# Left-over embedding rows copied by DMA instead of spread by matmuls, and the second group of a recommender tower reordered

## The chip, the core and the metric

The kernel runs on one core of a Trainium2 chip. Its time is device microseconds (us) of one execution. The core has four compute engines: TensorE (PE in the profile, PEld for its weight loads), VectorE (DVE), ScalarE (ACT) and GpSimd (POOL). SyncE (SP) only issues DMAs. Each engine takes its own instructions in order and waits on semaphores for the others. SP and ACT issue ordinary DMAs, each into a queue of its own, and POOL issues the indirect ones; all queues are served by the same 16 DMA engines. This kernel is written by hand, engine by engine: no scheduler moves anything.

## The reference, cut to what matters

Sixteen embedding rows per example are looked up, crossed with `r_x0` by one large product and sum, and the result goes through three dense layers.

```python
e = jnp.stack([tbl_0[ids[:, 0]], ..., tbl_15[ids[:, 15]]], axis=1)      # (2048, 16, 16)
A = jnp.repeat(x0, 16, axis=1)                                          # x0 is (2048, 39, 16)
Bm = jnp.repeat(xl, 39, axis=2).reshape(b, 16 * 39, 16)                 # xl is e
z = jnp.einsum('bnh,bnd,nk,khd,kd->bkh', A, Bm, alpha, w, hv[..., 0])
h = jnp.concatenate([z.reshape(2048, 256), dense_ctx], axis=1)
h = jnp.maximum(h @ W_top1 + b_top1, 0.0)                               # 272 -> 512
h = jnp.maximum(h @ W_top2 + b_top2, 0.0)                               # 512 -> 256
y = h @ W_top3                                                          # 256 -> 1
```

`Bm` repeats each of the 256 embedding values of an example (16 tables x 16 columns) 39 times and reads the row off in 16s. So a value i meets the field `first_f(i)` of `x0`, and for 38 of the 256 values the run of 39 crosses into the next field `last_f(i)`. Those 38 are the left-over rows.

## The kernel before

**Tiling.** The batch of 2048 is taken in eight groups of 256 (`GROUPS`, `GB`) and four quarters of 512 (`QUARTERS`, `QB`). The 256 embedding values lie on two tiles of 128 partitions: the outer tile holds eight of the nine small tables, the inner tile the seven gathered tables and the last small one.

**Small tables** are looked up by matmul, a quarter at a time, in 11 steps (`STEPS`, `look_up`, TensorE). Their operand is a one-hot of the low seven bits of the id, made on ScalarE (`make_onehots`: a `distance` and then the `onehot`, in two parts; `make_onehots(0, 0)` alone is on VectorE). VectorE masks each step's result by the high bits (`take_rows`), and `fold_outer` adds the steps into the outer bank. A look-up may not start until VectorE has taken the rows of the step two before it. Steps 0 to 5 of the next quarter are done in an odd slot and steps 6 to 10 in an even one (`STEPS_OF`), between the work of the groups.

**Gathered tables** come by 14 indirect DMAs per group on POOL (`e_all`, L419), 112 in all. After the 28 of the first two groups, POOL runs `split_dense` (L397 to L411), which waits for those gathers and for `dense_in` (five DMAs: four of `dense_t`, one of `w1d`), and only then goes on to group 2. `place_inner(g)` (L736) transposes the gathered rows into the inner bank; on TensorE it opens group g and waits for the group's gathers.

**Product and sum.** ScalarE copies the banks (`copy_outer`, `copy_inner`) to `e_outer` and `e_inner`. VectorE multiplies `x0` in place by the value of each partition (`multiply(g, tile, a)`, four units of 128x2048 per group; it reads the banks but waits for the copies). TensorE sums each unit with the coefficients (`contract`). Six buffers `xm` hold the units, so unit u+6 is loaded once unit u is contracted.

**Left-over rows.** `spread_left(g)` on TensorE (L746, L748) puts the 38 values on 76 partitions by two matmuls of `e_outer` and `e_inner` with 0/1 matrices; VectorE's `multiply_left(g)` (L631) multiplies them into `xl`, and `contract_left(g)` adds them to `z`.

**Dense layers.** `layer1(m)` waits for `dense_split` and `mlp_in` (the loads of `w1z` and `w2`) the first time, and for `z_sb` each time. ScalarE's `relu1`, `relu2`, `copy_z` and `copy_y` stand between the layers. `layer3(g-1)` closes group g.

**Order around the change.** In the kernel before, ScalarE issues the loads of `dense_t`, `w1d`, `w1z` and `w2`, does `copy_outer(0)`, makes the one-hots of the second quarter's first part (`make_onehots(1, 0)`, which waits for `lows`), and then does `copy_inner(0)`.

## Time and profile before

| what | value |
|---|---|
| median of 3 runs | 197.69 us (196.46 to 198.21) |
| the profiled execution | 198.73 us, of which its span 196.9 us |
| TensorE busy | 162.9 us, 83% of the span |
| VectorE busy | 132.3 us, 67% |
| GpSimd busy | 119.5 us, 61% |
| ScalarE busy | 63.6 us, 32% |
| moved by DMA | 48.23 MB, mean 245 GB/s |

Times inside the execution are counted from the start of the span. The profiled execution has 1.8 us outside its span and lies 1.0 us above the median. A busy share is a mean over stages with different limits, so the stages are read apart: the start up to about 83 us, the steady part, and the last two groups, which have no look-ups beside them.

### The profile page before, as it was taken

The numbers are of one execution on the slowest core, as the hardware profiler recorded it, in microseconds if no ns is written. First come the engines' busy times: TensorE is split into PE (matmuls) and PEld (weight loads), VectorE is DVE, ScalarE is ACT, GpSimd is POOL, SyncE is SP. The second block draws the span as 40 slices with busy tenths as digits, with TensorE's granted clock in tenths as the row PEclk, the third lists the DMA queues.
The fourth block names the chain that finished last, engine by engine and source line by source line (L and its number), as shares of the span: only waits on it lengthen the run. The fifth ranks groups of instructions, "written<-read, shape, count | busy, mean of one in ns | idle before, by whom it ended". The sixth has DMA issues, their size and how long they took to land.

```text
span 196.9 us, 3309 instructions
## 1 busy us (share of the span) xinstructions
PE 162.9 (83%) x1338; PEld 103.2 (52%) x1338; DVE 132.3 (67%) x110; ACT 63.6 (32%) x109; POOL 119.5 (61%) x126
## 2 busy tenths in 40 slices
PE   0999751003999599999999999999999999999883
PEld 0762210001546345784767478655856677667661
DVE  4688876003889985599959595995995599491000
ACT  3209610049411731328125712723201320320222
POOL 8777777708977777777777777777777730000000
PEclk9999996555899979999999999999999999999999
DMA  4599999999699819995999799899929978800000
GB/s 132 148 213 398 379 162 174 191 335 385 225 398 329 308 20 361 298 388 137 419 256 370 253 342 291 295 338 281 377 54 420 258 294 298 263 5 0 0 0 2
DMA packets 14681, 48.23 MB, mean 245 GB/s; under 512 B 3436, under 2 KB 7292, under 8 KB 9868
## 3 DMA queue, kind: packets, MB, share of 16 engines
q1 hardware_dynamic: 9580, 45.19, 69.5%
q10 hardware_dynamic: 1504, 1.93, 4.2%
q0 software_dynamic: 3584, 0.92, 3.6%
q8 instruction: 10, 0.16, 0.4%
q14 instruction: 3, 0.02, 0.0%
HBM read 47.99 MB, written 0.05 MB: 244 GB/s over the span
## 4 chain that ended last, share of the span: by engine, by line
PE 67%; DMA 14%; DVE 11%; issue 4%; ACT 3%; DVEq 0%
PE bank L798 15%; PE bank L759 15%; DMA lows<-low_d 13%; PE bank L790 12%; PE bank L712 6%; PE bank L769 4%; DVE xm L625 3%; PE bank L723 3%; DVE masked L612 2%; PE bank L706 2%; PE bank L783 2%; PE bank L746 2%; PE bank L748 2%; PE bank L691 1%; PE bank L726 1%
## 5 line engine op out<-in xcount | busy, mean ns | idle before, releaser
L419 POOL DMA_INDIRECT e_all<-tbl,idg_sb x112 | 106.3, 949 | 34.0 <-issue 33.7
L625 DVE TENSOR_TENSOR xm<-xm,bank 128x2048 f32<-128x2048 f32 x32 | 72.0, 2281 | 36.1 <-ACT e_inner L475 28.3
L798 PE MATMUL bank<-h_sb,w_sb 128*128 128x256 f32 x128 | 29.8, 386 | 0.7 <-ACT h_sb L487 0.7
L790 PE MATMUL bank<-z_sb,w1z_sb 128*128 128x256 f32 x128 | 28.9, 379 | 0.0
L712 PE MATMUL bank<-onehot,parts 128*128 128x512 f32 x72 | 26.1, 470 | 2.9 <-DVE masked L612 2.5
L798 PEld LDWEIGHTS bank<-h_sb,w_sb 128*128 128x128 f32 x128 | 23.7, 190 | 6.8 <-issue 2.9
L790 PEld LDWEIGHTS bank<-z_sb,w1z_sb 128*128 128x128 f32 x128 | 23.8, 190 | 2.9
L612 DVE SCALAR_TENSOR_TENSOR masked<-highs,const,bank 128x512 f32<-128x512 uint8 x32 | 22.8, 738 | 1.8 <-PE bank L712 1.8
L447 ACT ACTIVATE distance<-lows,const 128x1024 f16<-128x1024 uint8 (+1 forms) x14 | 16.5, 1230 | 21.9 <-DMA lows<-low_d 21.9
L712 PEld LDWEIGHTS bank<-onehot,parts 128*128 128x128 f32 x72 | 12.8, 204 | 14.5 <-DVE masked L612 9.9
L487 ACT ACTIVATE h_sb<-bank 128x512 f32<-128x512 f32 x16 | 9.6, 597 | 32.1 <-PE bank L790 32.1
L495 ACT ACTIVATE h_sb<-bank,const 128x256 f32<-128x256 f32 x16 | 6.7, 470 | 39.3 <-PE bank L798 39.3
L631 DVE TENSOR_TENSOR xl<-xl,bank 76x2048 f32<-76x2048 f32 x8 | 18.2, 2279 | 0.7 <-PE bank L748 0.7
L746 PE MATMUL bank<-e_outer,const 128*76 128x256 f32 x16 | 5.8, 446 | 14.7 <-ACT e_inner L475 14.7
L759 PE MATMUL bank<-xm,coef_g 128*32 128x256 f32 x256 | 16.8, 383 | 0.0
L759 PE MATMUL bank<-xm,coef_o 128*32 128x256 f32 x256 | 16.3, 398 | 0.0
L453 ACT ACTIVATE onehot<-distance 128x1024 fp32r<-128x1024 f16 (+1 forms) x14 | 15.2, 1135 | 0.0
L691 PE MATMUL bank<-wh_sb,range_sb 16*128 16x256 f32 x18 | 8.0, 638 | 5.1 <-DVE wh_sb L551 5.1
L759 PEld LDWEIGHTS bank<-xm,coef_o 128*32 128x32 f32 x256 | 7.8, 114 | 8.2 <-issue 2.9
L759 PEld LDWEIGHTS bank<-xm,coef_g 128*32 128x32 f32 x256 | 7.3, 109 | 8.5 <-issue 5.2
L746 PEld LDWEIGHTS bank<-e_outer,const 128*76 128x76 f32 x16 | 2.6, 168 | 16.1 <-ACT e_inner L475 15.1
L691 PEld LDWEIGHTS bank<-wh_sb,range_sb 16*128 16x128 f32 x18 | 5.8, 330 | 6.7 <-DVE wh_sb L551 5.1
(55 smaller groups left out, 127.5 us busy)
## 6 DMA issues: line engine op xcount, KB each, us to landing
xm<-x_main SPq DMA_DIRECT2D x32, 1024.0 KB, 8.6
xl<-x_left SPq DMA_DIRECT2D x8, 640.0 KB
e_all<-tbl,idg_sb POOLq DMA_INDIRECT x112
lows<-low_d SPq DMA_DIRECT2D x4, 320.0 KB, 10.3
highs<-high_d SPq DMA_DIRECT2D x4, 320.0 KB
lows<-low_d SPq DMA_DIRECT2D x4, 256.0 KB, 9.9
highs<-high_d SPq DMA_DIRECT2D x4, 256.0 KB, 9.5
xm<-small_tables SPq DMA_DIRECT2D x3, 192.0 KB, 2.5
```

The lines of the kernel that those rows point to most:

```text
L419: pool.indirect_dma_start(out=e_all[:, t, n * D:(n + 1) * D], out_offset=None, in_=tables[s], in_offset=bass.IndirectOffsetOnAxis(ap=idg_s ...
L447: act.activation(distance[:, first - start:first - start + count, :], lows[:, first:first + count, :], ACT.Abs, bias=minus_low_row).then_i ...
L453: act.activation(onehot[:, first:first + count, :], distance[:, first - start:first - start + count, :], ACT.Relu, scale=-1.0, bias=1.0).t ...
L612: dve.scalar_tensor_tensor(out[0:n], digits[0:n], rows[0:n], ps[0:n, :], ALU.is_equal, ALU.mult).then_inc(masked_ready, 1)
L625: dve.tensor_tensor(x, x, value.unsqueeze(1).broadcast_to([P, 8, GB]), ALU.mult).then_inc(product_ready, 1)
L631: dve.tensor_tensor(x, x, left_ps[0:LROWS, 0:GB].unsqueeze(1).broadcast_to([LROWS, LU, GB]), ALU.mult).then_inc(left_ready, 1)
L691: last = pe.matmul(out, range_sb[:, (3 * t + s) * P:(3 * t + s + 1) * P], wh_sb[:, :], start=(s != 1), stop=True, skip_group_check=True)
L712: last = pe.matmul(ps[:, :], parts[:, c, what * P:(what + 1) * P], onehot[:, what, :], start=(c == 0), stop=(c == PARTS - 1))
L746: pe.matmul(left_ps[0:LROWS, 0:GB], spread_o[:, 0:LROWS], e_outer[:, g // 2 % 2, g % 2 * GB:(g % 2 + 1) * GB], start=True, stop=False)
L759: last = pe.matmul(z_ps[32 * c:32 * c + 32, a * GB:(a + 1) * GB], coef[:, 8 * a + 2 * c + r, :], xm[:, u % RING, 2 * c + r, :], start=(til ...
L790: last = pe.matmul(h1_ps[i][:, a * GB:(a + 1) * GB], w1z_sb[:, k, cols], z_sb[:, k, :], start=False, stop=(k == 1), skip_group_check=True)
L798: last = pe.matmul(h2_ps[:, a * GB:(a + 1) * GB], w2_sb[:, c, a * P:(a + 1) * P], h1_sb[:, c, :], start=(a == 0 and c == 0), stop=(c == N1 ...
```

## The change

1. The two matmuls of `spread_left` go, with their matrices in `const` and their bank. ScalarE issues DMAs instead, from `e_outer` (three per quarter, `spread_outer`) and `e_inner` (three per group, `spread_inner`) to a new tile `e_left`. So that a DMA can pick the rows at a step of 16 partitions, the columns of each table are put in an order with the crossing ones first (`COLUMNS`), and the gathered tables are reordered. `multiply_left` reads `e_left` in SBUF where it read a bank in PSUM.
2. On ScalarE `copy_inner(0)` now stands ahead of `make_onehots(1, 0)`, and the loads of `w1d`, `w1z` and `w2` stand behind the left-over copies of group 0.
3. The look-ups of the second quarter all stand in group 1. Group 0 is contracted whole before the first of them, and in group 1 VectorE takes the rows of two steps ahead of each multiply.

```diff
-GATHERED = [0, 4, 5, 6, 7, 10, 13]
+GATHERED = [0, 5, 7, 10, 4, 6, 13]
...
+def crossing(s):
+    return [d for d in range(D) if last_f(s * D + d) != first_f(s * D + d)]
+COLUMNS = [crossing(s) + [d for d in range(D) if d not in crossing(s)] for s in range(S)]
+TILES = [OUTER, GATHERED + [LOOKED_UP[LAST]]]
+LEFT = [(0, 0, 0), (0, 1, 0), (1, 0, 0), (1, 1, 0), (1, 2, 4), (0, 2, 6)]
...
+        e_left = sb("e_left", [P, 4, GB])
...
                 if q >= 2:
-                    act.wait_ge(left_spread, 2 * (q - 1))
+                    act.wait_ge(outer_left[q % 2], 48 * (q // 2))
                 act.activation(e_outer[:, q % 2, :], outer_ps[:, :], ACT.Copy).then_inc(outer_copied, 1)
+
+            def spread_outer(q):
+
+                act.wait_ge(outer_copied, q + 1)
+                if q >= 2:
+                    act.wait_ge(left_ready, 2 * q - 2)
+                for b, (t, j, n) in enumerate(LEFT):
+                    if t == 0:
+                        rows = e_outer[16 * n + j:P:16, q % 2, :].unsqueeze(1).broadcast_to([8 - n, HH, QB])
+                        act.dma_start(e_left[LEFT_AT[b]:LEFT_AT[b] + (8 - n) * HH, 2 * q % 4:2 * q % 4 + 2, :].rearrange("p g b -> p (g b)"),
+                                      rows).then_inc(outer_left[q % 2], 16)
+
+            def spread_inner(g):
+
+                act.wait_ge(inner_copied, g + 1)
+                if g >= 4:
+                    act.wait_ge(left_ready, g - 3)
+                for b, (t, j, n) in enumerate(LEFT):
+                    if t == 1:
+                        rows = e_inner[16 * n + j:P:16, g % 2, :].unsqueeze(1).broadcast_to([8 - n, HH, GB])
+                        act.dma_start(e_left[LEFT_AT[b]:LEFT_AT[b] + (8 - n) * HH, g % 4, :], rows).then_inc(inner_left[g % 2], 16)
 
             def copy_inner(g):
                 act.wait_ge(transposed, g + 1)
                 if g >= 2:
-                    act.wait_ge(left_spread, g - 1)
+                    act.wait_ge(inner_left[g % 2], 48 * (g // 2))
                 act.activation(e_inner[:, g % 2, :], inner_ps[:, g % 2 * GB:(g % 2 + 1) * GB], ACT.Copy).then_inc(inner_copied, 1)
 
             def copy_z(g):
@@ -505,13 +546,16 @@
             act.wait_ge(ones_ready, 1)
             for i in range(4):
                 act.dma_start(dense_raw[32 * i:32 * i + 16, :], dense_t).then_inc(dense_in, 16)
-            act.dma_start(w1d_raw[:, :], w1d).then_inc(dense_in, 16)
-            act.dma_start(w1z_sb[:, :, :], w1z.rearrange("(a p) n -> p a n", p=P)).then_inc(mlp_in, 16)
-            act.dma_start(w2_sb[:, :, :], w2.rearrange("(a p) n -> p a n", p=P)).then_inc(mlp_in, 16)
             copy_outer(0)
-            make_onehots(1, 0)
+            spread_outer(0)
             for g in range(GROUPS):
                 copy_inner(g)
+                spread_inner(g)
+                if g == 0:
+                    act.dma_start(w1d_raw[:, :], w1d).then_inc(dense_in, 16)
+                    act.dma_start(w1z_sb[:, :, :], w1z.rearrange("(a p) n -> p a n", p=P)).then_inc(mlp_in, 16)
+                    act.dma_start(w2_sb[:, :, :], w2.rearrange("(a p) n -> p a n", p=P)).then_inc(mlp_in, 16)
+                    make_onehots(1, 0)
                 if g > 0:
                     relu1(g - 1, 0)
                     relu1(g - 1, 1)
@@ -520,6 +564,7 @@
                     make_onehots(q, (g + 1) % 2)
                 if g % 2 == 1 and g < GROUPS - 1:
                     copy_outer(g // 2 + 1)
+                    spread_outer(g // 2 + 1)
...
             def multiply_left(g):
                 dve.wait_ge(xl_in[g % 2], 16 * (g // 2 + 1))
-                dve.wait_ge(left_spread, g + 1)
+                dve.wait_ge(outer_left[g // 2 % 2], 48 * (g // 4 + 1))
+                dve.wait_ge(inner_left[g % 2], 48 * (g // 2 + 1))
                 x = xl[0:LROWS, g % 2, :, :]
-                dve.tensor_tensor(x, x, left_ps[0:LROWS, 0:GB].unsqueeze(1).broadcast_to([LROWS, LU, GB]),
+                dve.tensor_tensor(x, x, e_left[0:LROWS, g % 4, :].unsqueeze(1).broadcast_to([LROWS, LU, GB]),
                                   ALU.mult).then_inc(left_ready, 1)
 
             multiply_weights()
@@ -650,14 +696,17 @@
             multiply(0, 0, 1)
             multiply(0, 1, 0)
             multiply(0, 1, 1)
-            take_rows(1, 0)
-            take_rows(1, 1)
             multiply_left(0)
-            for j in range(2, 6):
+            for n, (tile, a) in enumerate(((0, 0), (0, 1), (1, 0), (1, 1))):
+                take_rows(1, 2 * n)
+                take_rows(1, 2 * n + 1)
+                multiply(1, tile, a)
+            for j in range(8, NSTEP):
                 take_rows(1, j)
-            multiply(1, 0, 0)
-            multiply(1, 0, 1)
-            for g in range(1, GROUPS):
+            multiply_left(1)
+            multiply(2, 0, 0)
+            multiply(2, 0, 1)
+            for g in range(2, GROUPS):
                 q = g // 2 + 1
...
-            def spread_left(g):
-                pe.wait_ge(inner_copied, g + 1)
-                if g >= 1:
-                    pe.wait_ge(left_ready, g)
-                else:
-                    pe.wait_ge(left_done, 1)
-                pe.matmul(left_ps[0:LROWS, 0:GB], spread_o[:, 0:LROWS], e_outer[:, g // 2 % 2, g % 2 * GB:(g % 2 + 1) * GB],
-                          start=True, stop=False)
-                pe.matmul(left_ps[0:LROWS, 0:GB], spread_g[:, 0:LROWS], e_inner[:, g % 2, :],
-                          start=False, stop=True).then_inc(left_spread, 1)
-
             def contract(g, tile, a):
                 u = main_unit(g, tile, a)
+                if u == 0:
+                    pe.wait_ge(left_done, 1)
                 if u == 2:
                     pe.wait_ge(coef_done, 4)
                 pe.wait_ge(product_ready, u + 1)
@@ -819,19 +859,31 @@
             pe.wait_ge(coef_done, 2)
             fold_outer(0)
             place_inner(0)
-            spread_left(0)
-            contract(0, 0, 0)
-            contract(0, 0, 1)
+            for tile, a in ((0, 0), (0, 1), (1, 0), (1, 1)):
+                contract(0, tile, a)
+            contract_left(0)
             look_up(1, 0)
             look_up(1, 1)
-            contract(0, 1, 0)
-            contract(0, 1, 1)
+            place_inner(1)
             look_up(1, 2)
             look_up(1, 3)
-            contract_left(0)
+            layer1(0)
             look_up(1, 4)
             look_up(1, 5)
-            for g in range(1, GROUPS):
+            contract(1, 0, 0)
+            contract(1, 0, 1)
+            look_up(1, 6)
+            look_up(1, 7)
+            contract(1, 1, 0)
+            look_up(1, 8)
+            look_up(1, 9)
+            layer2(0)
+            look_up(1, 10)
+            contract(1, 1, 1)
+            fold_outer(1)
+            contract_left(1)
+            layer3(0)
+            for g in range(2, GROUPS):
                 q = g // 2 + 1
                 first, end = STEPS_OF[g % 2]
                 more = q < QUARTERS
@@ -843,7 +895,6 @@
                 if more:
                     look_up(q, first + 2)
                     look_up(q, first + 3)
-                spread_left(g)```

On TensorE, from the first `place_inner` to the first `layer1` (L736/L785 is `place_inner`, L746 and L748 `spread_left`, L759/L799 `contract`, L706 and L712/L755 and L761 `look_up`, L769/L809 `contract_left`, L783 and L790/L823 and L830 `layer1`). Before:

```order
L736 MATMUL bank<-const,e_all 112x128 x2
L746 MATMUL bank<-e_outer,const 76x256
L748 MATMUL bank<-e_inner,const 76x256
L759 MATMUL bank<-xm,coef_o 32x256 x16
L712 MATMUL bank<-onehot,parts 128x512 x4
L759 MATMUL bank<-xm,coef_g 32x256 x16
L712 MATMUL bank<-onehot,parts 128x512 x4
L769 MATMUL bank<-xl,coef_l 32x256 x8
L706 MATMUL bank<-onehot,rest_rows 32x512 x4
L712 MATMUL bank<-onehot,parts 128x512 x2
L736 MATMUL bank<-const,e_all 112x128 x2
```

And now:

```order
L785 MATMUL bank<-const,e_all 112x128 x2
L799 MATMUL bank<-xm,coef_o 32x256 x16
L799 MATMUL bank<-xm,coef_g 32x256 x16
L809 MATMUL bank<-xl,coef_l 32x256 x8
L761 MATMUL bank<-onehot,parts 128x512 x4
L785 MATMUL bank<-const,e_all 112x128 x2
L761 MATMUL bank<-onehot,parts 128x512 x4
L823 MATMUL bank<-dense_sb,w1d_sb 128x256 x4
L830 MATMUL bank<-z_sb,w1z_sb 128x256 x8
L755 MATMUL bank<-onehot,rest_rows 32x512 x4
L761 MATMUL bank<-onehot,parts 128x512 x2
L799 MATMUL bank<-xm,coef_o 32x256 x16
```

The contraction of group 0 no longer has look-ups inside it, and `layer1(0)` has moved ahead of seven of the eleven look-up steps.

On ScalarE, over the same stretch (L469/L489 is `copy_outer`, L475/L516 `copy_inner`, L447 and L453/L467 and L473 `make_onehots`, L499 and L510 of the changed kernel the left-over DMAs). Before:

```order
L508 DMA w1d_raw<-w1d 128x512
L509 DMA w1z_sb<-w1z 128x2x512
L510 DMA w_sb<-w 128x4x256
L469 ACTIVATE e_outer<-bank 128x512
L447 ACTIVATE distance<-lows,const 128x1536
L447 ACTIVATE distance<-lows,const 128x1024
L453 ACTIVATE onehot<-distance 128x1536
L453 ACTIVATE onehot<-distance 128x1024
L475 ACTIVATE e_inner<-bank 128x256
```

And now:

```order
L489 ACTIVATE e_outer<-bank 128x512
L499 DMA e_left<-e_outer 16x1x512 x2
L499 DMA e_left<-e_outer 4x1x512
L516 ACTIVATE e_inner<-bank 128x256
L510 DMA e_left<-e_inner 16x1x256 x2
L510 DMA e_left<-e_inner 8x1x256
L555 DMA w1d_raw<-w1d 128x512
L556 DMA w1z_sb<-w1z 128x2x512
L557 DMA w_sb<-w 128x4x256
L467 ACTIVATE distance<-lows,const 128x1536
L467 ACTIVATE distance<-lows,const 128x1024
```

`copy_inner(0)` has moved ahead of the one-hots, six small DMA issues have been added, and the three weight loads are issued later.

Later in the program ScalarE has three more issues behind every `copy_inner` and behind every `copy_outer`. At the end of group 1 (L536 is `relu2(0)`, which `layer3(0)` waits for) it reads now:

```order
L489 ACTIVATE e_outer<-bank 128x512
L499 DMA e_left<-e_outer 16x1x512 x2
L499 DMA e_left<-e_outer 4x1x512
L536 ACTIVATE h_sb<-bank,const 128x256 x2
L522 ACTIVATE z_sb<-bank 128x512
```

Before, the same place had the copy and `relu2(0)` with nothing between them.

## Rows read from the trace of the kernel before

**Rows 1.** The chain that ended last, in order of time: start us, us, what.
```profile
17.35 24.75 DMA lows<-low_d
...
47.37 1.13 PE bank L746 x2
...
82.86 0.36 PE bank L736 x2
...
89.02 0.43 PE bank L746 x2
89.45 0.43 PE bank L748 x2
```

**Rows 2.** Costliest groups of the page: line, shapes, count | busy, mean ns | idle before.
```profile
L612 DVE SCALAR_TENSOR_TENSOR masked<-highs,const,bank 128x512 f32<-128x512 uint8 x32 | 22.8, 738 | 1.8 <-PE bank L712 1.8
L495 ACT ACTIVATE h_sb<-bank,const 128x256 f32<-128x256 f32 x16 | 6.7, 470 | 39.3 <-PE bank L798 39.3
```

**Rows 3.** Timeline of VectorE in the start: start us, us, what [idle before].
```profile
28.38 4.49 DVE L625 TENSOR_TENSOR xm<-xm,bank 128x2048 f32<-128x2048 f32 x2 [1.11 <-ACT e_outer L469]
47.42 4.48 DVE L625 TENSOR_TENSOR xm<-xm,bank 128x2048 f32<-128x2048 f32 x2 [14.55 <-ACT e_inner L475]
```

**Rows 4.** Timeline of TensorE in the start.
```profile
32.01 0.67 PE L736 MATMUL bank<-const,e_all 128*112 128x128 f32 x2 [4.38 <-DMA e_all<-tbl,idg_sb]
57.38 1.07 PE L706 MATMUL bank<-onehot,rest_rows 128*32 128x512 f32 x8
60.96 0.74 PE L783 MATMUL bank<-dense_sb,w1d_sb 128*128 128x256 f32 x4
61.54 3.62 PE L790 MATMUL bank<-z_sb,w1z_sb 128*128 128x256 f32 x16
```

**Rows 5.** Timeline of TensorE, the opening of group 7.
```profile
169.69 0.43 PE L736 MATMUL bank<-const,e_all 128*112 128x128 f32 x2
```

**Rows 6.** Timeline of POOL: gathers, `split_dense`, and the last gather.
```profile
38.61 0.95 POOL L419 DMA_INDIRECT e_all<-tbl,idg_sb  x1 [0.30 <-issue]
45.04 0.61 POOL L400 CAST w1d_sb<-w1d_raw 128x512 fp32r<-128x512 f32 x1 [5.49 <-DMA e_all<-tbl,idg_sb]
50.40 4.58 POOL L410 TENSOR_TENSOR dense_sb<-xl,dense_sb 64x2048 fp32r<-64x2048 f32 x1
55.26 0.98 POOL L419 DMA_INDIRECT e_all<-tbl,idg_sb  x1 [0.27 <-POOL dense_sb L410]
158.90 0.94 POOL L419 DMA_INDIRECT e_all<-tbl,idg_sb  x1 [0.30 <-issue]
```

**Rows 7.** Stretches: busy us by engine, granted clock, DMA share, GB/s.
```profile
20.00:24.00 4.00, 3.73 (x12) 1.29 (x12) 3.42 (x6) 2.71 (x13) 3.07 (x4) 1.00 1.03 396
24.00:32.00 8.00, 2.78 (x24) 0.81 (x24) 6.85 (x8) 0.60 (x1) 6.17 (x7) 0.91 1.06 169
32.00:38.00 6.00, 0.67 (x2) 0.27 (x2) 0.87 (x1) 0.00 (x0) 4.48 (x6) 0.50 1.01 185
```

**Rows 8.** DMA issues to 60 us: KB each, median us from issue to landing.
```profile
xl<-dense_t ACTq DMA_DIRECT2D x4, 128.0 KB, 9.8
w1z_sb<-w1z ACTq DMA_DIRECT2D x1, 512.0 KB, 20.9
w_sb<-w ACTq DMA_DIRECT2D x1, 512.0 KB, 28.4
idl_sb<-ids_l SPq DMA_DIRECT2D x1, 72.0 KB, 2.0
```

**Rows 9.** Timeline of ACT's own DMA queue and of VectorE's left-over product.
```profile
23.05 0.49 ACTq L510 DMA_DIRECT2D w_sb<-w  x1
...
90.83 2.28 DVE L631 TENSOR_TENSOR xl<-xl,bank 76x2048 f32<-76x2048 f32 x1
```

**Rows 10.** Timeline of VectorE and POOL at 7 us, operands all in SBUF.
```profile
6.23 1.03 DVE L547 TENSOR_TENSOR parts<-xm,parts 128x384 fp32r<-128x384 f32 x2 [1.14 <-ACT parts L437]
7.01 1.07 POOL L419 DMA_INDIRECT e_all<-tbl,idg_sb  x1 [0.30 <-issue]
```

More of the change, by code:

```diff
@@ L66, in last_f, with left_first @@
     return (REP * i + REP - 1) // FLAT
-def pair_tables():
-    outer = [(first_f(s * D + d), s * D + d) for s in OUTER for d in range(D)]
-    inner = [(first_f(s * D + d), s * D + d) for s in GATHERED + [LOOKED_UP[LAST]] for d in range(D)]
-    extra = [(last_f(i), i) for i in range(FLAT) if last_f(i) != first_f(i)]
-    left = extra * HH
-    left = left + [(-1, -1)] * (P - len(left))
-    return outer, inner, left, len(extra)
-PAIRS_O, PAIRS_G, PAIRS_L, NX = pair_tables()
-LROWS = NX * HH
+def crossing(s):
[3 more added lines that the diff above has]
+LEFT = [(0, 0, 0), (0, 1, 0), (1, 0, 0), (1, 1, 0), (1, 2, 4), (0, 2, 6)]
+def left_first():
+    at, firsts = 0, []
+    for _, _, n in LEFT:
+        firsts.append(at)
+        at += (8 - n) * HH
+    return firsts, at
+LEFT_AT, LROWS = left_first()
+def pair_tables():
+    outer, inner = [[(first_f(s * D + d), s * D + d) for s in tables for d in COLUMNS[s]] for tables in TILES]
+    left = []
+    for t, j, first in LEFT:
+        for s in TILES[t][first:]:
+            i = s * D + crossing(s)[j]
+            left += [(last_f(i), i)] * HH
+    assert len(left) == LROWS and len(set(left)) == sum(len(crossing(s)) for s in range(S))
+    return outer, inner, left + [(-1, -1)] * (P - LROWS)
+PAIRS_O, PAIRS_G, PAIRS_L = pair_tables()
 TILE_ORDER = [0, 2, 1]
@@ L149, in shape_constants @@
     hh = np.zeros((P, HH))
[L150 removed]
+    hh[np.arange(LROWS), np.arange(LROWS) % HH] = 1
     c[:, CONST["part"]] = hh
@@ L244, in dlrm_tower @@
         look_ps = bank[0:2]
-        outer_ps, inner_ps, left_ps, z_ps = bank[2:6]
+        outer_ps, inner_ps = bank[2:4]
+        z_ps = bank[5]
         h1_ps = bank[6:8]
@@ L290, in dlrm_tower @@
         inner_copied = sem("inner_copied")
-        left_spread = sem("left_spread")
+        outer_left = [sem(f"outer_left{i}") for i in range(2)]
+        inner_left = [sem(f"inner_left{i}") for i in range(2)]
         product_ready = sem("product_ready")
@@ L882 @@
     row = _np.arange(LOADED)
-    part = _np.minimum(row // NX, HH - 1)
+    part = row % HH
     left = x0[_np.array([f for f, _ in PAIRS_L[:LOADED]])].reshape(LOADED, LU, HH, GROUPS, GB)[row, :, part]
-    small = [rows_to(flat(tables[f"tbl_{s}"]), 10 * P).reshape(10, P, D).transpose(1, 0, 2) for s in LOOKED_UP]
+    by_column = {s: flat(flat(tables[f"tbl_{s}"])[:, COLUMNS[s]]) for s in range(S)}
+    small = [rows_to(by_column[s], 10 * P).reshape(10, P, D).transpose(1, 0, 2) for s in LOOKED_UP]
     small = [t[:, 0:8].reshape(P, P) for t in small] + [small[n][:, 8:10].reshape(P, 2 * D) for n in REST]
@@ L899 @@
         "ids_g": flat(ids[:, GATHERED].reshape(B // P, P, NG).transpose(1, 0, 2)),
-        **{f"tbl_{s}": flat(tables[f"tbl_{s}"]) for s in GATHERED},
+        **{f"tbl_{s}": by_column[s] for s in GATHERED},
         "small_tables": _np.concatenate(small, 1),
```

14 lines of the change are left out of this document (2 added, 12 removed).

## The prediction, made before the changed kernel was run

> **What bounds the kernel now.** I read the chain of waits first. From 82.9 us to the end it runs almost wholly on TensorE, and in every group both spread matmuls stand in it, 0.43 us each [rows 1]. So what TensorE is spared there shortens the run, until something else is late. Ahead of that the chain lies for 24.75 us on one DMA, `lows` for the second quarter's one-hots, which lands at 42.1 [rows 1]. The timelines of VectorE and TensorE show what it holds up: VectorE stands still for 14.55 us before the inner half of group 0, because it waits for `copy_inner(0)`, which on ScalarE is queued behind those one-hots [rows 3], though TensorE had placed the inner rows by 32.7 [rows 4].
>
> Then I looked for the engine that is next. POOL's timeline has 28 gathers up to 39.6, a wait of 5.49 for their landing, 9.9 us of `split_dense` (45.04 to 54.98), and 84 gathers from 55.26 to 159.84 [rows 6]. That is (158.90 - 55.26)/83 = 1.249 us per gather and 17.5 per group of 14. TensorE opens group 2 at 82.86 [rows 1] and group 7 at 169.69 [rows 5], 86.8 us for five groups, of which the last is short for lack of look-ups. POOL is paced by its own issue, and nothing in the change touches that. Between its last issue and the opening of group 7 lie 9.85 us, landing included: **this is all the room there is**.
>
> **What the change removes.**
> 1. *Spread matmuls.* 0.86 us per group [rows 1]. Five lie between the openings of groups 2 and 7 (4.3 us), one behind it (0.86).
> 2. *The wait for `copy_inner(0)`.* The inner half of group 0 is multiplied from 33, not 47.4. Group 0 is contracted whole by about 42, under the wait for `lows`, and the look-ups of the second quarter start as soon as their one-hots exist, at about 45.
> 3. *What is late next.* TensorE then does four look-up steps and stands before `layer1(0)`, which started at 60.96 [rows 4]. That needs `dense_split`, so POOL's chain (54.98 before), and `mlp_in`. `w_sb` landed at 23.05 + 28.4 = 51.4 [rows 8, 9]. It is now issued some 12 us later, but between 40 and 51.4 the queue moved `w1z` and `w2`, 1 MB, so all three loads (1.25 MB) from 35.5 on take some 14.3 us at that rate: 50, or a few us more, as units 6 and 7 now load beside them. With the full 28.4 it would be 64. I take 54 for the start of `layer1(0)`; POOL's chain is the nearer row. Bounds 52 and 64.
>
> **What it adds or moves.**
> 4. *From `layer1(0)` to the opening of group 2.* Before: 82.86 - 60.96 = 21.9 us. Out goes one spread, which ran at half clock here (granted clock 0.50 since TensorE fell idle [rows 7], 1.13 for one of the two [rows 1]), 1.9. In come two more look-up steps, 1.5 (1.07 for the larger [rows 4]). TensorE waits before `layer1(0)` in both orders or soon after it and runs some 4 us at half clock: even. New is `relu2(0)`: on ScalarE it now stands behind `copy_outer(1)` and three DMA issues of 0.49 [rows 9], and takes 2 x 0.47 [rows 2], while TensorE has only `contract_left(1)` to do before `layer3(0)`. That is some 2 us of waiting. Sum 21.9 - 1.9 + 1.5 + 2 = 23.5, so group 2 opens at 77.5, against 82.86.
> 5. *VectorE's order in group 1*: five products of 2.24 [rows 3] and eleven takes of about 0.7 [rows 2], 18.9 us. Seven of the takes wait for look-ups behind `layer1(0)`, and from there VectorE needs about 15 us (three products and seven takes, with waits between): it ends near 73, beside `fold_outer(1)`. Cost nothing, and if `layer1(0)` comes late, it shifts with it.
> 6. *Left-over DMAs.* Per group 1.5 us of issue on ScalarE, whose next step waits for TensorE anyway; ScalarE is a third busy. The landing: no such DMA is in the trace. The rows give 2.0 (a lone load at the start) and 9.8 (loads beside full queues) [rows 8]. I take 5, the small packets having a queue nearly to themselves. In group 2 `e_inner` was ready 0.8 us after the opening and the left product started at 90.83, 8.0 after it [rows 9], so 5 + 0.8 + 1.5 fits, and TensorE needs the product only some 6 us later: nothing, even at 9.8. In group 0 the landing is hidden by the wait for `lows`.
> 7. *The left product reads SBUF twice* now. Same length: the split at 7 us, 384 columns from SBUF twice, took 0.52 per product [rows 10], in line with 2.24 for 2048.
> 8. *The gathers of group 1 and POOL's restart.* The slow stretch of DMA is 24 to 38 us, at 169 and 185 GB/s against 396 before it, the share full throughout [rows 7]. In it stand the four `dense_t` loads, `xl` and the first weights. Only the weights move. If they were what slowed it, the gathers would land right behind their issue, at 39.6 + 2.0 = 41.6 and POOL restarts 3.4 us sooner; if not, they land at 45.0. I take 44, so `dense_split` at 53.9.
>
> The Trainium skill bears on point 8: the page "SBUF — State Buffer", section "Door 1: The DMA port swizzle", says that a transfer's rate follows how many of the 16 ports its partitions reach. By that rule the `dense_t` and `xl` loads, which touch part of the partitions, are the slow ones, and moving the weights brings little: POOL at 45.0. That would make the sum 1 us larger.
>
> **The sum.** TensorE's own chain opens group 7 at 77.5 + 86.8 - 4.3 = 160.0. The gathers of group 7 are issued by 159.84 - 1.0 = 158.8 and land between 2.0 and 5.5 later [rows 8, 6]; I take 3.3: 162.1. The later one decides, so **the gathers of group 7 become the bound**, and some 4 of the 11 us that TensorE is spared are lost in a wait before the last `place_inner`. From there 196.9 - 169.69 = 27.2, less 0.86: the span ends at 188.4. Plus 1.8 outside it is 190.2; the median of before lies 1.0 under its profiled execution, so 189.2 for the median, 8.5 us less.
>
> **Rivals.**
> - *A, TensorE stays the bound* (0.12). POOL restarts at 42 and the last gather lands within 2.5. Group 7 opens at 160.0, median 187.1; with `layer1(0)` at 52, 186. For it: the wait of 5.49 is all DMA backlog. Against: the slow loads stay.
> - *B, slips of a few us* (0.20): last gathers landing 5.5 late, POOL disturbed for 0.1 to 0.5 us by each left product (one gather beside an SBUF-twice product took 1.07 against 0.94 [rows 10]), late left-over rows in groups 6 and 7. 190.5 to 194.
> - *C, the weights come late* (0.10). `w_sb` lands at 64. Group 2 opens at 87.5, group 7 at 170.0, and the median is 197.1, no gain; halfway, 192.
> - *D, slower: POOL is locked out by the left product* (0.06). If a gather's issue waits out each left product, the six products before the last gather cost up to 6 x 2.28 = 13.7 us of POOL, now the bound: 189.2 + 13.7 = 203. It turns into a loss from 8.5/6 = 1.4 us each. For it: those products now read SBUF twice and POOL is issuing 80% of the time. Against: the 0.13 of [rows 10], on one that overlapped by 0.25 only, so it is thin evidence.
> - *E, the change is empty* (0.02): the front gains nothing and the gathers hold the rest. 196 to 198.
>
> The page "SBUF — State Buffer", section "Who interferes with whom", of the Trainium skill says that a VectorE instruction with two SBUF inputs contends with a GpSimd instruction that reads SBUF, and that the later one blocks until the first is done; it also infers that descriptor generation needs only the write side, which a product of two tensors leaves free. The first sentence makes D, the second rejects it; no run here shows which.
>
> **Chances.** The forecast has 0.50. A change of 1% (2 us) is about what can be told from none. Under 195.7: forecast, A, B and most of C, 0.84. Within 1%: parts of C and E, 0.09. Slower: D, 0.06, and 0.01 for what I don't see. The range takes in A below and B above with half of C: 186 to 194.5.
>
> **What would show it.** Right: no idle before VectorE's inner product of group 0; `layer1(0)` at 52 to 56, released by `dense_split`; a TensorE wait on `e_all` of 1 to 4 us before the last `place_inner`; POOL's gathers still 1.25 apart. A gap before `layer3(0)` on `relu2`. Wrong if that last wait is missing (then A), if `layer1(0)` starts behind 58 (C), if gathers beside L677 take 2 us or more (D), or if `contract_left` waits for L677 in the steady groups (point 6).

## The result, and the profile after

| | before | changed |
|---|---|---|
| median | 197.62 us (196.31 to 199.22, 10 runs) | 205.14 us (200.72 to 207.01, 10 runs) |
| the profiled execution, its span | 198.73 us, 196.9 | 206.34 us, 204.5 |
| GpSimd busy | 119.5 us | 130.0 us |

The ratio is 1.019, 95% interval 1.011 to 1.027: the change makes the kernel slower, where the prediction had 189.2 us in 186 to 194.5. The ratio takes from each kernel only the runs within 1.5% of its fastest (of the changed kernel two, 200.72 and 201.74 us), while the medians lie 1.038 apart and the profiled execution is one of the longer ones. What happened is rival D, to which it gave 0.06.

From the page of the changed kernel: busy time of the engines, the chain that ended last by engine, and the group of the gathers (busy, mean ns of one | idle before).

```profile
PE 164.9 (81%) x1306; PEld 103.9 (51%) x1306; DVE 132.5 (65%) x110; ACT 64.3 (31%) x109; POOL 130.0 (64%) x126
...
POOL 62%; issue 17%; PE 12%; DMA 6%; ACT 1%; POOLq 1%
...
L439 POOL DMA_INDIRECT e_all<-tbl,idg_sb x112 | 116.7, 1042 | 34.0 <-issue 33.7
```

Before, 67% of the chain was TensorE and none of it POOL. Now 79% of it is POOL and the pauses between its issues. The mean of one gather is 1042 ns, where nearly all of [rows 6] take 0.94 us. A mean of 112 hides which ones are long, so I read POOL's timeline (start us, us, what [idle before]).

```profile
73.84 2.00 POOL L439 DMA_INDIRECT e_all<-tbl,idg_sb  x1 [0.30 <-issue]
76.14 0.94 POOL L439 DMA_INDIRECT e_all<-tbl,idg_sb  x1 [0.30 <-issue]
...
107.97 2.36 POOL L439 DMA_INDIRECT e_all<-tbl,idg_sb  x1 [0.30 <-issue]
...
147.68 3.06 POOL L439 DMA_INDIRECT e_all<-tbl,idg_sb  x1 [0.30 <-issue]
...
166.01 2.91 POOL L439 DMA_INDIRECT e_all<-tbl,idg_sb  x1 [0.30 <-issue]
...
169.23 0.94 POOL L439 DMA_INDIRECT e_all<-tbl,idg_sb  x1 [0.30 <-issue]
```

And VectorE's timeline, its left-over products.

```profile
72.74 2.28 DVE L677 TENSOR_TENSOR xl<-xl,e_left 76x2048 f32<-76x2048 f32 x1
...
107.23 2.28 DVE L677 TENSOR_TENSOR xl<-xl,e_left 76x2048 f32<-76x2048 f32 x1
...
147.63 2.28 DVE L677 TENSOR_TENSOR xl<-xl,e_left 76x2048 f32<-76x2048 f32 x1
...
165.82 2.29 DVE L677 TENSOR_TENSOR xl<-xl,e_left 76x2048 f32<-76x2048 f32 x1 [2.42 <-DMA e_left<-e_inner]
```

Each long gather lies over a left-over product and ends 0.8 us after it: the product that starts at 72.74 ends at 75.02, its gather at 75.84; 109.51 and 110.33; 149.91 and 150.74; 168.11 and 168.92. Six gathers are that long, of 2.00, 2.81, 2.36, 3.03, 3.06 and 2.91 us; over 0.94 each that is 10.5 us together, as much as POOL's busy time grew (130.0 less 119.5). The product itself kept its length (2.28, as in [rows 9]).

TensorE's timeline shows where this ends up.

```profile
54.95 1.20 PE L823 MATMUL bank<-dense_sb,w1d_sb 128*128 128x256 f32 x4 [6.24 <-POOL dense_sb L430]
55.94 5.03 PE L830 MATMUL bank<-z_sb,w1z_sb 128*128 128x256 f32 x16
...
79.22 0.60 PE L846 MATMUL bank<-h_sb,const 128*1 128x64 f32 x16 [2.70 <-ACT h_sb L536]
80.01 0.68 PE L785 MATMUL bank<-const,e_all 128*112 128x128 f32 x2 [0.18 <-DMA e_all<-tbl,idg_sb]
...
175.80 0.46 PE L785 MATMUL bank<-const,e_all 128*112 128x128 f32 x1 [4.56 <-DMA e_all<-tbl,idg_sb]
```

Group 2 opens at 80.0, 2.9 us earlier than before [rows 1]; group 7 opens at 175.8, 6.1 later than before [rows 5], behind a wait of 4.56 for its gathers. The last of these was issued by 170.17, and TensorE went on 5.6 us later (such a time, from the end of the last issue to TensorE's restart, is called the landing below). The granted clock falls behind such waits (busy us by engine, granted clock, DMA share, GB/s):

```profile
79.50:82.90 3.40, 3.22 (x24) 2.54 (x15) 3.10 (x2) 0.76 (x3) 2.49 (x4) 0.53 1.02 367
170.00:175.00 5.00, 1.25 (x36) 0.69 (x28) 2.50 (x2) 0.74 (x3) 0.17 (x1) 0.98 0.64 175
175.00:182.00 7.00, 6.20 (x19) 5.20 (x20) 5.00 (x3) 0.98 (x2) 0.00 (x0) 0.52 0.02 6
```

### The profile page after: what moved, and what is told of

Same layout as the page of the kernel before. It is cut to its first block, busy times and chain, and to the rows that moved or that the text cites. A ratio compares the mean times of both kernels' runs of the same rounds, so it can differ in the third digit from the quotient of the medians.

```text
span 204.5 us, 3280 instructions
## 1 busy us (share of the span) xinstructions
PE 164.9 (81%) x1306; PEld 103.9 (51%) x1306; DVE 132.5 (65%) x110; ACT 64.3 (31%) x109; POOL 130.0 (64%) x126
## 4 chain that ended last, share of the span: by engine, by line
POOL 62%; issue 17%; PE 12%; DMA 6%; ACT 1%; POOLq 1%
POOL e_all L439 56%; DMA e_all<-tbl,idg_sb 6%; PE bank L830 4%; PE bank L838 4%; POOL dense_sb L430 2%; PE bank L799 2%; POOL w1d_sb L428 1%; POOL dense_sb L422 1%; POOL xl L413 1%; PE bank L823 1%; POOLq L194 1%; PE bank L809 0%; ACT h_sb L536 0%; PE bank L785 0%; POOL w1d_sb L420 0%
## 5 line engine op out<-in xcount | busy, mean ns | idle before, releaser
L439 POOL DMA_INDIRECT e_all<-tbl,idg_sb x112 | 116.7, 1042 | 34.0 <-issue 33.7
L830 PE MATMUL bank<-z_sb,w1z_sb 128*128 128x256 f32 x128 | 32.6, 413 | 0.0
L761 PE MATMUL bank<-onehot,parts 128*128 128x512 f32 x72 | 28.8, 513 | 1.6 <-DVE masked L657 1.3
L830 PEld LDWEIGHTS bank<-z_sb,w1z_sb 128*128 128x128 f32 x128 | 26.5, 212 | 4.0
L677 DVE TENSOR_TENSOR xl<-xl,e_left 76x2048 f32<-76x2048 f32 x8 | 18.3, 2283 | 5.5 <-DMA e_left<-e_inner 5.4
L761 PEld LDWEIGHTS bank<-onehot,parts 128*128 128x128 f32 x72 | 14.5, 230 | 13.3 <-DVE masked L657 7.6
L467 ACT ACTIVATE distance<-lows,const 128x1024 f16<-128x1024 uint8 (+1 forms) x14 | 16.6, 1231 | 14.3 <-DMA lows<-low_d 14.3
L799 PE MATMUL bank<-xm,coef_g 128*32 128x256 f32 x256 | 17.3, 383 | 1.4 <-DVE xm L670 1.4
L536 ACT ACTIVATE h_sb<-bank,const 128x256 f32<-128x256 f32 x16 | 6.7, 470 | 34.0 <-PE bank L838 31.9
L799 PE MATMUL bank<-xm,coef_o 128*32 128x256 f32 x256 | 17.1, 410 | 0.0
L785 PE MATMUL bank<-const,e_all 128*112 128x128 f32 x16 | 4.4, 366 | 12.2 <-DMA e_all<-tbl,idg_sb 12.2
L809 PE MATMUL bank<-xl,coef_l 76*32 76x256 f32 x128 | 9.3, 411 | 4.3 <-DVE xl L677 4.3
L799 PEld LDWEIGHTS bank<-xm,coef_g 128*32 128x32 f32 x256 | 7.3, 109 | 10.6 <-issue 5.1
L823 PE MATMUL bank<-dense_sb,w1d_sb 128*128 128x256 f32 x32 | 6.9, 347 | 7.1 <-POOL dense_sb L430 6.2
L657 DVE SCALAR_TENSOR_TENSOR masked<-high_rest,const,bank 128x512 f32<-128x512 uint8 (+1 forms) x8 | 5.9, 738 | 9.6 <-PE bank L755 9.6
```

Source lines behind the costliest of these rows:

```text
L439: pool.indirect_dma_start(out=e_all[:, t, n * D:(n + 1) * D], out_offset=None, in_=tables[s], in_offset=bass.IndirectOffsetOnAxis(ap=idg_s ...
L467: act.activation(distance[:, first - start:first - start + count, :], lows[:, first:first + count, :], ACT.Abs, bias=minus_low_row).then_i ...
L657: dve.scalar_tensor_tensor(out[0:n], digits[0:n], rows[0:n], ps[0:n, :], ALU.is_equal, ALU.mult).then_inc(masked_ready, 1)
L677: dve.tensor_tensor(x, x, e_left[0:LROWS, g % 4, :].unsqueeze(1).broadcast_to([LROWS, LU, GB]), ALU.mult).then_inc(left_ready, 1)
L761: last = pe.matmul(ps[:, :], parts[:, c, what * P:(what + 1) * P], onehot[:, what, :], start=(c == 0), stop=(c == PARTS - 1))
L799: last = pe.matmul(z_ps[32 * c:32 * c + 32, a * GB:(a + 1) * GB], coef[:, 8 * a + 2 * c + r, :], xm[:, u % RING, 2 * c + r, :], start=(til ...
```

## The experiments

**The theory:** a gather cannot finish its issue while a left-over product with both operands in SBUF runs. **The rivals:** POOL is held up by something else that the change brought (the small DMAs, the new order), or the loss lies in TensorE's waits and its clock.

**1. The same product, reading PSUM.** Only the operand is another. The left-over part of `z` is not computed; the DMAs to `e_left` stay, and so do the waits for them.

```diff
-dve.tensor_tensor(x, x, e_left[0:LROWS, g % 4, :]...
+dve.tensor_tensor(x, x, bank[4][0:LROWS, 0:GB]...
```

> The changed kernel, but the left product takes its second operand from a PSUM bank instead of e_left in SBUF (the bank holds other values, so the left-over part of the sum is not computed; it still waits for the same DMAs). Theory 1 (a gather on POOL that starts during a product with two SBUF operands waits out the product: six gathers of 2.00 to 3.06 us against 0.94 in the changed kernel, 10.5 us in all): every gather lasts 0.94, the last is issued by 159.6, group 7 opens near 163 with a TensorE wait of 1 to 4 us before it, and the median is 188 to 191. Theory 2 (the new DMAs or the earlier x0 loads hold up POOL's descriptor work): the long gathers stay and the time stays at 203 to 207. Theory 3 (the loss is on TensorE, from half clock and late left-over rows): it stays over 200 whatever the gathers do.

Measured: 194.79 us (194.24 to 195.75), 0.988 of before (0.985 to 0.992), where the changed kernel stands at 1.019; between the medians over all runs lie 10.35 us. POOL, VectorE and TensorE in their timelines:

```profile
74.03 0.94 POOL L439 DMA_INDIRECT e_all<-tbl,idg_sb  x1 [0.30 <-issue]
75.28 0.94 POOL L439 DMA_INDIRECT e_all<-tbl,idg_sb  x1 [0.30 <-issue]
...
158.97 0.94 POOL L439 DMA_INDIRECT e_all<-tbl,idg_sb  x1 [0.30 <-issue]
```

```profile
74.92 2.28 DVE L677 TENSOR_TENSOR xl<-xl,bank 76x2048 f32<-76x2048 f32 x1
```

```profile
56.22 1.22 PE L823 MATMUL bank<-dense_sb,w1d_sb 128*128 128x256 f32 x4 [6.71 <-DMA w_sb<-w]
57.24 5.91 PE L830 MATMUL bank<-z_sb,w1z_sb 128*128 128x256 f32 x16
...
81.74 0.43 PE L785 MATMUL bank<-const,e_all 128*112 128x128 f32 x2
...
107.12 0.73 PE L761 MATMUL bank<-onehot,parts 128*128 128x512 f32 x2 [0.57 <-DVE masked L657]
...
167.59 0.43 PE L785 MATMUL bank<-const,e_all 128*112 128x128 f32 x2
```

The gather beside the product keeps its 0.94, the last issue is back at 158.97 (158.90 before [rows 6]), and group 7 opens with no wait. The operand alone is the loss. But 194.8 is not 189.2, and the expectation written for this run (188 to 191, group 7 near 163 behind a wait for the gathers) missed too; that part of the miss is taken up below.

**2. The reverse: the kernel before, with that operand in SBUF.** The rows of `parts` stand in for the left-over values, so the left-over part is not computed. Nothing else of the change is there.

```diff
-dve.tensor_tensor(x, x, left_ps[0:LROWS, 0:GB]...
+dve.tensor_tensor(x, x, parts[0:LROWS, 0, 0:GB].bitcast(F32)...
```

> The kernel before, but the left product takes its second operand from SBUF (the tile parts, other values, so the left-over part is not computed; nothing else is changed, no DMA added). Theory 1: a long gather at each left product from group 1 to about group 6, 1 to 2.1 us more each and some 9 us in all; group 7 opens some 3.5 to 4.5 us later than 169.7, since 6 to 7 us of room lay there, and the median is 200.5 to 202.5. Theories 2 and 3: nothing changes, 196.5 to 199.

Measured: 207.30 us (205.9 to 208.82), 1.051 (1.045 to 1.056). The timelines of VectorE, POOL and TensorE:

```profile
52.62 4.65 DVE L631 TENSOR_TENSOR xl<-xl,parts 76x2048 f32<-76x2048 f32 x1
...
73.05 2.28 DVE L631 TENSOR_TENSOR xl<-xl,parts 76x2048 f32<-76x2048 f32 x1
```

```profile
50.54 4.58 POOL L410 TENSOR_TENSOR dense_sb<-xl,dense_sb 64x2048 fp32r<-64x2048 f32 x1
55.39 2.73 POOL L419 DMA_INDIRECT e_all<-tbl,idg_sb  x1 [0.27 <-POOL dense_sb L410]
...
73.41 2.75 POOL L419 DMA_INDIRECT e_all<-tbl,idg_sb  x1 [0.30 <-issue]
...
172.10 0.94 POOL L419 DMA_INDIRECT e_all<-tbl,idg_sb  x1 [0.30 <-issue]
```

```profile
178.62 0.43 PE L736 MATMUL bank<-const,e_all 128*112 128x128 f32 x2 [4.09 <-DMA e_all<-tbl,idg_sb]
```

Seven gathers of 2.45 to 3.02 us push the last issue from 158.90 [rows 6] to 172.10, and it lands 5.6 us later, as in the changed kernel. A single operand, with no small DMA and no new order, makes the loss, and a larger one than expected (200.5 to 202.5): the long gathers cost 13.1 us and not some 9, and the room for them was smaller than the 6 to 7 us that the expectation took. The first two lines show the lock the other way round as well: in group 0 the left-over product begins while POOL's own product of `split_dense` runs, until 55.12, and takes 4.65 us in place of 2.28. It ends at 57.27, and the gather that POOL issued meanwhile ends 0.85 later. The one that comes second waits, whichever engine that is.

**3. The two parts of the change apart.** First the new orders alone, with the spread matmuls kept (`spread_left(1)` ahead of `layer1(0)`):

```diff
-act.dma_start(w1d_raw[:, :], w1d).then_inc(dense_in, 16)
...
 copy_outer(0)
-make_onehots(1, 0)
 for g in range(GROUPS):
     copy_inner(g)
+    if g == 0:
+        act.dma_start(w1d_raw[:, :], w1d).then_inc(dense_in, 16)
...
+        make_onehots(1, 0)
...
 spread_left(0)
-contract(0, 0, 0)
-contract(0, 0, 1)
+for tile, a in ((0, 0), (0, 1), (1, 0), (1, 1)):
+    contract(0, tile, a)
+contract_left(0)
 look_up(1, 0)
 look_up(1, 1)
...
+spread_left(1)
+layer1(0)
 look_up(1, 4)
 look_up(1, 5)
...
```

> The kernel before with the new orders alone (copy_inner(0) ahead of the one-hots, weight loads behind it, group 0 contracted whole, the second quarter's look-ups in group 1), the spread matmuls kept and no left-over DMAs. Theory 1: group 2 opens at 76 to 78, TensorE's chain and the gathers both reach group 7 at about 163.5, no long gather, median 190 to 193. Theory 3 (the new order itself loses): over 197.

Measured: 196.78 us (195.69 to 199.1), 0.999 (0.995 to 1.002): no change, where 190 to 193 was expected. TensorE's timeline:

```profile
55.16 1.22 PE L787 MATMUL bank<-dense_sb,w1d_sb 128*128 128x256 f32 x4 [3.58 <-DMA w_sb<-w]
...
79.23 0.43 PE L740 MATMUL bank<-const,e_all 128*112 128x128 f32 x2 [1.12 <-DMA e_all<-tbl,idg_sb]
...
167.73 0.43 PE L740 MATMUL bank<-const,e_all 128*112 128x128 f32 x2
```

Of 3.6 us gained at the opening of group 2, 2.0 are left at that of group 7: from 80.5 to 84.0 the granted clock is 0.55, behind TensorE's wait. Even these 2.0 do not show in the medians; the profiled execution of before lies 1.0 above its own. The other part alone, the left-over DMAs in the old orders:

> The other part of the change alone: left-over rows by DMA and the single left product from SBUF, with all orders of the kernel before (one-hots ahead of copy_inner(0), weight loads ahead of the copies, the second quarter's look-ups as before). Theory 1: six or seven gathers of 2.0 to 3.1 us, POOL's last issue at 170 to 173, group 7 opens at 176 to 179 behind a TensorE wait on e_all of 4 to 9 us, median 203 to 207: all of the loss is in this part. Theory 3 (the loss comes from the new order): below 199.

Measured: 206.07 us (205.45 to 206.97), 1.046 (1.038 to 1.055). It has seven long gathers (2.28 to 2.90), and the last issue stands at 170.94, with a landing of 4.4 us:

```profile
176.30 0.43 PE L781 MATMUL bank<-const,e_all 128*112 128x128 f32 x2 [4.62 <-DMA e_all<-tbl,idg_sb]
```

**4. Is the lock per instruction?** The changed kernel, with the product cut into four, and everything computed.

```diff
+for i in range(0, LU, 2):
+    x = xl[0:LROWS, g % 2, i:i + 2, :]
+    last = dve.tensor_tensor(x, x, e_left[...].broadcast_to([LROWS, 2, GB]), ALU.mult)
+last.then_inc(left_ready, 1)
```

> The changed kernel with the left product cut into four instructions of 512 columns each (same values, same operands). Theory 1a (what holds the gather up is one instruction, and POOL gets in between two): gathers lengthened by at most 0.6 us each, 2 to 4 us in all, median 191 to 195. Theory 1b (VectorE takes the port again ahead of POOL): still 2.0 to 3.2 us for six gathers, and 203 to 208. Theory 2: 203 to 207 either way.

Measured: 194.90 us (194.38 to 196.32), 0.991 (0.988 to 0.995). VectorE and POOL:

```profile
73.50 2.49 DVE L678 TENSOR_TENSOR xl<-xl,e_left 76x512 f32<-76x512 f32 x4
```

```profile
74.38 1.23 POOL L439 DMA_INDIRECT e_all<-tbl,idg_sb  x1 [0.30 <-issue]
...
160.42 0.94 POOL L439 DMA_INDIRECT e_all<-tbl,idg_sb  x1 [0.30 <-issue]
```

The four take 2.49 us in place of 2.28, and the longest gather beside them takes 1.42. So the lock holds for one instruction, and POOL gets in between two of them. Another way to the same end: ScalarE copies `e_left` into a PSUM bank, and the product reads that.

> The changed kernel, but ScalarE copies each group's e_left (76x256) into a free PSUM bank behind relu1, and the left product reads that bank. All of the reference is computed. Theory 1 (the lock of POOL by products with two SBUF operands is the whole difference between 205 and the 194.8 of the run with PSUM operand): no long gather, 193.5 to 196. Theory 2 (with real left rows something else holds): over 200.

Measured: 195.17 us (194.46 to 195.73), 0.989 (0.982 to 0.997); no long gather is left. Both cures compute everything and are equal within their intervals; the cut costs ScalarE nothing.

**5. What stands between 194.9 and 189.2?** Experiment 4 with `relu2(0)` ahead of `copy_outer(1)` and its DMA issues:

> The left product in four instructions, and in group 1 relu2(0) ahead of copy_outer(1) and its three DMA issues on ScalarE. Theory 1 (in the run with four instructions two bounds lie close together: TensorE's chain opens group 7 at 166.2, and the gathers, with a landing 5.9 behind the last issue, at 167.2): the wait of 2.70 before layer3(0) and the half clock behind it (80.5 to 83.9) go, group 2 opens at 77 to 78, TensorE's chain reaches group 7 3 to 4.5 earlier, but waits for the gathers there: only 0 to 1.2 us less in all, 193.5 to 195. Theory 4 (the gathers of group 7 are no bound): the whole 4.4 us arrive, 190 to 191.

Measured: 194.06 us (193.44 to 194.93), 0.983 (0.976 to 0.990). TensorE:

```profile
80.17 0.43 PE L788 MATMUL bank<-const,e_all 128*112 128x128 f32 x2 [2.00 <-DMA e_all<-tbl,idg_sb]
...
167.26 0.43 PE L788 MATMUL bank<-const,e_all 128*112 128x128 f32 x2 [1.20 <-DMA e_all<-tbl,idg_sb]
```

The wait for `relu2(0)` goes, and one for the gathers takes its place, here and before group 7. The next kernel relieves POOL: `split_dense` moves to VectorE, the rows behind `multiply(0, 1, 1)` and the weights behind `multiply(1, 0, 1)`.

> As the run with relu2(0) first, and split_dense moved from POOL to VectorE (dense rows behind the inner product of group 0, weights behind the second product of group 1), so that POOL gathers without a break. Theory 1 (gathers were the bound of group 7): POOL's last gather is issued by about 145, no TensorE wait on e_all in the later groups, TensorE's chain decides: group 7 opens at 158 to 162.5, median 185 to 190. Theory 4 (TensorE's own chain with its half-clock stretches is all there is): no more than 1 us below the run with relu2(0) first.

Measured: 201.01 us (199.57 to 202.96), 1.013 (1.004 to 1.021), slower than before, where 185 to 190 was expected. TensorE, and from the DMA view of 30 to 60 us the load of `w2` (KB, us to landing):

```profile
64.81 1.22 PE L824 MATMUL bank<-dense_sb,w1d_sb 128*128 128x256 f32 x4 [13.49 <-DMA w_sb<-w]
```

```profile
w_sb<-w ACTq DMA_DIRECT2D x1, 512.0 KB, 29.1
```

SyncE used to issue the loads of `xl` and `lows` behind `split_dense`. Now these go out between 41 and 47 us, and the load of `w2` takes 29.1 us beside them, where it took 20.1 in the changed kernel. That is rival C's mechanism, brought on by a faster engine. One more wait on SyncE mends it:

```diff
 sp.wait_ge(dense_split, 1)
+sp.wait_ge(mlp_in, 32)
```

> As the run with split_dense on VectorE, and SyncE waits for the loads of w1z and w2 before it issues xl of group 1 and all that follows (in that run these loads were issued 14 us earlier than before, and w_sb landed 29.1 us after its issue instead of 20 to 21, so that layer1(0) started at 64.8 instead of 56). If that crowding was its whole loss: layer1(0) starts at 52 to 56, group 2 opens at 76 to 79, no wait on e_all in the later groups, group 7 opens at 160.5 to 164 and the median is 187 to 191. If the loss was VectorE's added work: 196 to 201 again.

Measured: 195.17 us (193.78 to 195.53), 0.989 (0.986 to 0.993). Group 2 opens at 80.07, group 7 at 167.11 with no wait for the gathers, whose last issue starts at 147.38. POOL has some 13 us in hand, and yet the time is that of experiment 4, not the 187 to 191 that was expected: `layer1(0)` starts later than in the kernel of 194.06 us (56.49), and now waits for VectorE.

```profile
58.03 1.19 PE L825 MATMUL bank<-dense_sb,w1d_sb 128*128 128x256 f32 x4 [6.33 <-DVE w1d_sb L677]
...
82.55 0.74 PE L825 MATMUL bank<-dense_sb,w1d_sb 128*128 128x256 f32 x4 [1.11 <-ACT y_sb L523]
```

From group 2 to group 3 it takes 19.06 us, where the kernel of 194.06 us took 17.85, though the granted clock stays at 1.00 from 80 to 92: TensorE waits 1.11 for `y_sb`, which on ScalarE stands behind `copy_outer(1)` and its three DMA issues, and twice for VectorE's takes (0.47 and 0.26). So with POOL free, waits for VectorE and ScalarE take the place of those for the gathers. With POOL so far ahead, the uncut product can be put back:

> The same with the left product in one instruction from SBUF as in the changed kernel, so the lock of POOL is back: six or seven gathers of 2.0 to 3.1 us, 10 to 13 us in all, but POOL starts group 2 some 15 us sooner, its last issue falls at 155 to 159 and lands 4 to 6 later. If the lock costs only through POOL's place as the bound: within 2 us of the run beside it. If the lock itself costs VectorE or TensorE: 5 us or more above it.

Measured: 194.31 us (193.79 to 195.02), 0.987 (0.980 to 0.995). POOL and TensorE:

```profile
107.66 2.79 POOL L423 DMA_INDIRECT e_all<-tbl,idg_sb  x1 [0.30 <-issue]
...
154.97 0.94 POOL L423 DMA_INDIRECT e_all<-tbl,idg_sb  x1 [0.30 <-issue]
```

```profile
166.37 0.43 PE L786 MATMUL bank<-const,e_all 128*112 128x128 f32 x2
```

The long gathers are back (1.89 to 3.03), and show no cost in the time: the lock is a loss only where POOL decides.

**6. The odd groups.** In experiment 1 TensorE waits 0.57 us for VectorE's take before the fifth look-up of an odd group. The kernel of 195.17 us (`split_dense` on VectorE, weights first, product in four), with that look-up behind the first contraction:

```diff
-if more and g % 2 == 1:
-    look_up(q, first + 4)
 contract(g, 0, 0)
+if more and g % 2 == 1:
+    look_up(q, first + 4)
 contract(g, 0, 1)
```

> As the run with the weights first, and in odd groups the fifth look-up step stands behind contract(g, 0, 0) instead of ahead of it. In the odd groups the wait on VectorE's take (0.57 before this look-up) took the place of the spread matmul; there it goes. Three odd groups, of which group 3 and 5 have look-ups: 0.6 to 1.6 us less than the run with the weights first. If the fold waits instead: the same.

Measured: **193.05 us** (192.89 to 193.23), 0.981 (0.974 to 0.987), computing everything: it beats both kernels. Group 7 opens 2.1 us earlier than in the kernel of 195.17 us, but 1.2 of that is there at the opening of group 2 (78.91 against 80.07), ahead of any look-up that was moved. The move itself is worth the other 0.9, in groups 3 and 5 (18.76 us each in place of 19.2):

```profile
165.00 0.43 PE L787 MATMUL bank<-const,e_all 128*112 128x128 f32 x2
```

Does it need POOL to be free? The same move on the kernel whose `split_dense` is still on POOL:

> The kernel with the left product in four parts and relu2(0) first, with split_dense still on GpSimd, and with the fifth look-up step of each odd group behind the first unit contracted. Theory (the gathers of group 7 decide there, their last issue ending at 161.4 and landing at 167.2): TensorE comes earlier to the opening of group 7, at about 165, and waits there some 2.3 us for e_all in place of 1.2; group 7 opens at 167.0 to 167.5 and the time is 193.8 to 194.4, no gain over the kernel without the move (194.06). Rival (TensorE's chain decides and the wait of 1.2 is an accident of that run): group 7 opens near 166 and the time is 193.0, as in the kernel with split_dense on VectorE; then taking GpSimd free brought nothing.

Measured: 195.78 us (193.54 to 199.96, 10 runs), 0.990 (0.984 to 0.995). POOL and TensorE:

```profile
160.40 1.25 POOL L439 DMA_INDIRECT e_all<-tbl,idg_sb  x1 [0.30 <-issue]
```

```profile
164.77 0.41 PE L849 MATMUL bank<-h_sb,const 128*1 128x64 f32 x16
168.57 0.43 PE L788 MATMUL bank<-const,e_all 128*112 128x128 f32 x2 [3.39 <-DMA e_all<-tbl,idg_sb]
```

TensorE is ready at 165.2 and waits 3.4 us: no gain from the move, as the theory has it, though the landing of 6.9 us made the time longer than expected (193.8 to 194.4). Neither of the two moves alone helps the kernel of 194.06 us. Together they stand at 0.981 of before against its 0.983, and those intervals overlap, so a gain of both over that kernel is not shown.

## Why the prediction was wrong, point by point

**The step that failed is point 7.** It asked only whether the product itself becomes longer. It did not in the changed kernel; what the SBUF operand costs stands on POOL, some 1.75 us for each of six products. The price of rival D was nearly right (10.5 us found on POOL, up to 13.7 named). The weight of 0.06 was not, and the point from which it turns into a loss was less than 1.4 us each: that was worked out from a gain of 8.5 us, and without the lock only 2.8 are there (197.62 less 194.79). With the 5.6 us of landing the gathers would then come about 2 us ahead of TensorE, so that my estimate from these two figures is 0.8 us each. The only row beside it, 1.07 against 0.94 for a gather that a short product overlapped by 0.25 us [rows 10], I read by its length, and called it thin. By its end it says more: the gather ends at 8.08, the two products at 7.26, and the 0.82 between them is the tail of every long gather above. I read it now as the same lock, caught near its end, on the very engine that the sum had just made the bound.

The Trainium skill, page "SBUF — State Buffer", section "Who interferes with whom", says that the later of such a pair blocks until the first is done: the trace agrees, with the tail of 0.8 us, and in experiment 2 in both directions. The same section's inference that a product of two tensors leaves descriptor generation free, which the prediction named as what rejects D, does not hold for the gathers here, as experiments 1 and 2 show. These gathers take their row numbers from a tile in SBUF (`idg_sb`), so the section's sentence on GpSimd instructions that read SBUF may be the one that covers them; no run here tells the two apart.

**The room was smaller than taken.** I read 9.85 us between the last issue and the opening of group 7 [rows 5, 6] and took 3.3 of it as landing. The landing was 5.6 us in the changed kernel and in experiment 2, 4.4 with the left-over DMAs in the old orders, and 6.9 in the last experiment. The spare time was therefore about 4 us, and that is why in experiment 2 13.1 us of longer gathers, with nothing saved on TensorE, cost 10.

**The sum was also 5.6 us short without the lock.** Experiment 1 (194.8) shows it, with terms of TensorE's chain mis-sized in three places:
- *Point 3 and the second term of point 4.* `layer1(0)` started at 56.2, not 54, released by `w2`: that load landed 20.7 us after its issue, where I took 14.3 for all three. Its second part took 5.9 us, where it took 3.62 [rows 4]. Both orders do wait there, but before the change the granted clock was 1.00 again by then (52 to 60 us), and now it is 0.50. "Even" was wrong. From `layer1(0)` to group 2 it was 25.5 us, not 23.5.
- *The wait for `relu2(0)`*: 2.70, near the 2 that I took, but with a tail that I did not count. From 82.4 to 85.8 the granted clock is 0.50, and from group 2 to group 3 it took 17.87 us where 16.3 was expected (17.14 before, less 0.86).
- *Point 1 in the odd groups.* 19.22 us, as before (19.24): of the spread's 0.86 nothing was gained. TensorE now waits 0.57 for VectorE's take, and moving the look-up brought the group to 18.76, where 18.4 was expected. Where the last 0.4 went is not settled. In the even groups the whole 0.86 was gained (16.28 against 17.14, 13.26 against 14.13).

Together they are 2.2 + 2.0 + 1.6 + 1.7 = 7.5 (the last for two odd groups), which takes the predicted 160.0 of the chain to the 167.59 of experiment 1, but for 0.1. TensorE then comes later than the gathers, so that POOL, which I had as the bound at 162.1, isn't it there.

**Point 8 failed too, by 1 us.** POOL restarted at 44.94 in the changed kernel and at 45.12 in experiment 1, against 45.04 before; I took 44. So the last issue ended at 159.91 in experiment 1, not 158.8.

**The chances do not add up.** The forecast, A and B have 0.82 together, so "most of C" (0.10) on top makes more than 0.84.

**Right:** point 2, shown by VectorE's timeline, with none of the 14.55 us of idle time [rows 3] inside the four products of group 0:

```profile
28.36 8.88 DVE L670 TENSOR_TENSOR xm<-xm,bank 128x2048 f32<-128x2048 f32 x4 [1.13 <-ACT e_outer L489]
```

`layer1(0)` was released, as forecast, by `split_dense` at 54.95 in the changed kernel, with `w2` landing 20.1 us after its issue at 34.59, so within a microsecond of it. Point 5 held: VectorE ended group 1 at 75.0 (forecast 73), not on the chain. Point 6 held: the left-over rows were late for VectorE in some groups (2.42 in group 6), but TensorE waited for that product in group 0 alone, where it stands still anyway. And POOL is the engine that is next behind TensorE, with the gathers about 2 us ahead of it by the estimate above.

**Open:** why the changed kernel scatters over 6 us where the one before does over 3. That the phase of product and gather differs from run to run, and with it the length of each lock, would fit, but only one execution of it was profiled, and experiment 2, with the same lock, scattered over 3 us only. Why the left-over DMAs, of 8 to 32 KB, took up to 6.9 us from the end of their last issue to their reader is open too (33.59 to 40.23 in the changed kernel, 34.26 to 41.19 in the kernel with ScalarE's copy).
